# The scan stage's prefetch of `u_b` and `sres_b` gets semaphores of its own

## The diff under test

`u_b` and `sres_b` are loaded with a second rotating set `rY`. The wait before the closing operations of a real chunk is on that set; the wait at the start of a chunk (`ev_cur`) then counts `d_b`, `du_b`, `Bb_b` and, for real chunks, `Cb_b`. Order of issue, sizes and buffers of the loads are as they were.

```diff
+    rY = Rot(es, nc, "rY")
-    ROTS = [rA, rB, rSl]
+    ROTS = [rA, rB, rSl, rY]
...
+        yld_next = None
         for ch in range(NCH):
...
             if ch + 1 < NCH:
                 if ch + 1 == NRE:
+                    rY.begin()
                     syE.wait_ge(cL.sem, a2st['spill'])
-                    rB.dma(syE, out=sres_b[:], in_=sres_sp[NRE])
-                    rB.dma(syE, out=u_b[:], in_=u_sp[NRE])
+                    rY.dma(syE, out=sres_b[:], in_=sres_sp[NRE])
+                    rY.dma(syE, out=u_b[:], in_=u_sp[NRE])
+                    yld_next = rY.tok()
...
                     bchain(syE, Cb_b, NST, ch + 1)
             if real:
+                yld_cur = yld_next
                 ve.wait_ge(cT.sem, zmm_T)
-                ve.wait_ge(*ev_cur)
+                ve.wait_ge(*yld_cur)
...
                 if ch + 1 < NCH:
+                    rY.begin()
                     syE.wait_ge(cV.sem, cV.n)
-                    rB.dma(syE, out=u_b[:], in_=u_sp[ch + 1])
-                    rB.dma(syE, out=sres_b[:], in_=sres_sp[ch + 1])
+                    rY.dma(syE, out=u_b[:], in_=u_sp[ch + 1])
+                    rY.dma(syE, out=sres_b[:], in_=sres_sp[ch + 1])
+                    yld_next = rY.tok()
             if ch + 1 < NCH:
                 ev_next = rB.tok()
```

## The program it belongs to

```python
def step(h, inp):                       # one time step of the recurrence
    u_i, d_i, B_i, C_i = inp
    dA = jnp.exp(d_i[:, None, :] * A[None, :, None])
    h = h * dA + d_i[:, None, :] * B_i[:, :, None] * u_i[:, None, :]
    y_i = jnp.sum(h * C_i[:, :, None], axis=1)
    return (h, y_i)
_, ys = lax.scan(step, h0, xs)
y = ys.transpose(1, 0, 2) + xi * D_param
y = y * jax.nn.silu(res)
```

## Baseline

| | us |
|---|---|
| median of 2 runs | 8172.7 (8159.39 and 8186.02) |
| the profiled execution, its own time | 8199.83 |
| its span, slowest core (core 3) | 8198.3 |
| spans of the eight cores | 8097.2 to 8198.3 |
| VectorE busy | 4786.6 (58%) |
| TensorE busy | 3811.0 (46%) |
| ScalarE busy | 1401.1 (17%) |

### Its profile

How to read it: one execution, slowest core, us unless ns; L and a number is a source line. 1 busy time by engine, 2 the same in 40 slices (tenths; PEclk the granted TensorE clock), 3 DMA queues, 4 the chain that set the end, 5 groups by cost and what they waited for, 6 DMA issues and landing times.

```text
span 8198.3 us, 43746 instructions; the slowest of 8 cores (8097.2 to 8198.3 us)
## 1 busy us (share of the span) xinstructions
PE 3811.0 (46%) x16512; PEld 2024.5 (25%) x16512; DVE 4786.6 (58%) x1408; ACT 1401.1 (17%) x1270; POOL 247.3 (3%) x252
## 2 busy tenths in 40 slices
PE   3887343233233300535344343535345558676766
PEld 2766232222222200212111121212111123232322
DVE  1211087688778886969778696969773322322222
ACT  0111032233223331211112121211110000000000
POOL 0000000000000000000000000000000000000000
PEclk9998676666666655767666676767677779888888
DMA  6434777766786623031220303031212167576665
GB/s 99 116 107 121 114 115 108 118 94 103 109 121 98 102 56 61 5 62 24 43 35 31 67 0 67 6 61 24 42 31 68 47 115 136 109 127 118 119 125 101
DMA packets 469388, 657.57 MB, mean 80 GB/s; under 512 B 34014, under 2 KB 362078, under 8 KB 448174
## 3 DMA queue, kind: packets, MB, share of 16 engines
q0 software_dynamic: 380816, 352.01, 28.2%
q1 hardware_dynamic: 88366, 302.77, 16.3%
HBM read 813.27 MB, written 134.87 MB: 116 GB/s over the span
## 4 chain that ended last, share of the span: by engine, by line
DVE 54%; DMA 19%; PE 15%; another core or an unknown queue 6%; SPq 3%; issue 2%; ACT 1%; DVEq 0%; ACTq 0%; POOLq 0%; POOL 0%
DVE h_b L121 27%; DVE dBu L121 14%; DMA wr<-WrT 9%; DVE y_acc L121 8%; PE PP L993 3%; SPq L97 3%; PE PP L412 2%; DMA sres_b<-sres_sp 2%; PE PP L467 1%; DMA wr<-WsT 1%; PE PP L814 1%; PE PP L427 1%; DMA gbc_b<-gbc_b 1%; DMA Cb_b<-W_dt 1%
## 5 line engine op out<-in xcount | busy, mean ns | idle before, releaser
L121 DVE TENSOR_TENSOR_SCAN h_b<-dAb,dBu 128x4112 f32<-128x4112 f32 x256 | 2233.6, 8725 | 91.7 <-ACT dBu L121 64.3
L712 PE MATMUL PP<-y_acc,sid 128*128 128x512 f32 x2048 | 1195.8, 749 | 1988.5 <-DVE y_acc L121 1988.5
L563 PE MATMUL PP<-y_acc,Cb_b 128*128 128x256 bf16 x4096 | 678.1, 337 | 1435.7 <-DMA Cb_b<-W_dt 843.5
L712 PEld LDWEIGHTS PP<-y_acc,sid 128*128 128x128 f32 x2048 | 488.5, 246 | 2695.2 <-issue 2695.2
L121 DVE TENSOR_TENSOR dBu<-du_b,Bb_b 128x4096 f32<-128x4096 f32 x256 | 1132.9, 4425 | 26.7
L121 ACT ACTIVATE dAb<-d_b,A_bc 128x4096 f32<-128x4096 f32 x256 | 950.6, 3713 | 976.4 <-DMA sres_b<-sres_sp 575.9
L993 PE MATMUL PP<-ue,wr 128*128 128x512 bf16 x4096 | 932.8, 391 | 218.3 <-DVE ue L121 110.3
L563 PEld LDWEIGHTS PP<-y_acc,Cb_b 128*128 128x128 bf16 x4096 | 483.9, 120 | 1606.5 <-issue 1463.8
L121 DVE TENSOR_TENSOR du_b<-d_b,du_b 128x4096 f32<-128x4096 f32 x16 | 70.8, 4426 | 988.7 <-DMA Bb_b<-bc_hbm 536.7
L993 PEld LDWEIGHTS PP<-ue,wr 128*128 128x128 bf16 x4096 | 406.7, 100 | 746.0 <-issue 298.6
L121 DVE TENSOR_TENSOR y_acc<-h_b,Cb_b 128x4096 f32<-128x4096 f32 x128 | 566.5, 4426 | 13.7 <-DVE h_b L121 0.5
(11 more groups left out here) (104 smaller groups left out, 1972.0 us busy)
## 6 DMA issues: line engine op xcount, KB each, us to landing
Cb_b<-W_dt POOLq DMA_DIRECT2D x128, 1024.0 KB, 12.0
wr<-WrT POOLq DMA_DIRECT2D x64, 2048.0 KB, 15.1
u_sp<-u_b SPq DMA_DIRECT2D x20, 2048.0 KB, 6.7
d_sp<-sres_b POOLq DMA_DIRECT2D x16, 2048.0 KB, 10.1
d_b<-d_sp SPq DMA_DIRECT2D x16, 2048.0 KB, 10.8
du_b<-u_sp SPq DMA_DIRECT2D x16, 2048.0 KB, 11.4
Bb_b<-bc_hbm SPq DMA_DIRECT2D x16, 2048.0 KB, 59.4
u_b<-u_sp SPq DMA_DIRECT2D x12, 2048.0 KB, 49.7
```

The costliest lines, as they stand in the source:

```text
L121: inst = fn(*a, **k)
L563: cT.inc(te.matmul(pb[bb][:, 0:TA], slab[:, kt * 256 + i * 128: kt * 256 + (i + 1) * 128], xib2[:, kt * TA:(kt + 1) * TA], start=(kt == 0) ...
L712: cT.inc(te.matmul(PP[:, zb * 512:(zb + 1) * 512], sid128[:], y_acc[:, zb * 512:(zb + 1) * 512], start=(n == 0), stop=(n == NST - 1)), 1 i ...
```

## Expected

VectorE was taken to set the time, standing still 381.0 us at seven boundaries until `sres_b` landed. Saving 7 x 9.2 = 64 us would take 8172.7 to about 8108 us, range 8075 to 8145 us.

## On the chip

Run time went down by 1.8%.

| | before | after |
|---|---|---|
| median, us | 8197.18 (10 runs) | 8052.81 (11 runs) |
| lowest and highest, us | 8159.39 to 8272.1 | 8013.15 to 8087.71 |
| profiled execution, slowest core, us | 8198.3 | 8060.9 |
| spans of the eight cores, us | 8097.2 to 8198.3 | 7955.8 to 8060.9 |
| VectorE busy on that core, us | 4786.6 | 4786.7 |

The ratio of the time after to the time before is 0.9823, with a 95% interval of 0.9797 to 0.9849: 1.8% faster, about 144 us between the medians, where 64 us had been forecast. The interval has 0.98 inside it, so the runs do not say on which side of 2% the gain lies. The forecast started from 8172.7 us, the median of two runs; that of ten is 24.5 us higher, so the two gains, 64 and 144 us, are the fair comparison, and not the two times. VectorE's busy time is the same, so all of the gain is waiting that went away.

A forecast was written before the change was run, and what follows sets the result against it.

The forecast's parts named there:

- nothing new would be waited for: At the seven boundaries: no operation added, load order and sizes kept, `u_b` and `sres_b` needed only a whole chunk later.
- the eighth wait: Ahead of the first real chunk: 71.0 us, already ends with `Cb_b`, issued last there; the change leaves it alone.
- The sum: Over the seven boundaries between real chunks: 7 x 9.2 = 64 us saved, 0.8%.
- the 9.2 us of a boundary: Saving per boundary: 11.6 us at the longest wait, less 2.4 us because the mean wait is shorter.
- The strongest way to a slower time: At each boundary, `Cb_b` stretched past `sres_b`'s present landing by another 11 us or so: about 8250 us; slower by over 2%: 2%.

## Review

### Why the prediction was right in its direction and too small in its size

Three words for what follows. A boundary is the place between two real chunks, seven in all, where VectorE stands still until the loads for the next chunk are there. The landing of a load is the time from its issue to its arrival. The offset of a pair is the time by which one of two neighbouring cores (0 and 1, 2 and 3, and so on) issues its `Cb_b` at a boundary later than the other; the earlier one is called the leader, the other the follower.

**What was right.** The prediction held that the time is set, at each of the seven boundaries, by VectorE waiting for `sres_b`, that the change would shift this wait to `Cb_b`, and that nothing new would be waited for. The profile after shows this: `Cb_b` ends all eight waits, VectorE's busy time is 4786.7 us (4786.6 before), and the seven waits fell from 381.0 to 243.8 us on the slowest core, by 137.2 us, where its span became 137.4 us shorter. That the eighth wait, ahead of the first real chunk, would stay was right too (71.0 and 74.4 us).

**The step that failed.** The sum took `Cb_b` to land as late as it had before, 68.1 us after its issue, at each of the seven boundaries: 9.2 us saved each, 64 us in all. For the first boundary that is nearly right: on the slowest core the landing was 71.3 us and the wait 7.7 us shorter (53.93 to 46.18), and over the eight cores 11.2 us shorter (53.1 to 41.9). From there the landing fell at every boundary, to 43.2 us at the last, and the mean wait to 17.7 us. The term that was mis-sized is thus the 9.2 us of a boundary: it measured 19.6 us on the mean of the seven on the slowest core (137.2 / 7). A landing time was treated as a property of the load. It is one of the load and of what the neighbouring core does at the same time.

**The main cause of the measured gain.** It has two parts. The fixed part is the shorter list of loads to wait for, which is had at the first boundary already; the other is that the two cores of a pair drift apart, so that `Cb_b` lands earlier at each boundary. Over the eight cores the sum of the seven waits fell by 164.4 us on the mean (370.3 to 205.9): 7 x 11.2 = 78 us are the fixed part and 86 us the drift. On the slowest core it is 7 x 7.7 = 54 us and 83 us of the 137.2: the fixed part is near the 64 us forecast, and the drift was not in the sum. The chain is this:

1. `Bb_b` and `Cb_b` are broadcasts, in which every partition gets a copy of the same rows. While both cores of a pair load theirs, each gets about 43 GB/s; with the other core quiet, one gets 79 to 90. Beside the other core's `u_b` and `sres_b`, at 350 and 355 GB/s, a broadcast got 44 to 53.
2. The pair reaches each boundary with an offset. Before, it stays at 24 to 28 us, and at the boundary looked at the follower spends 17 x 3 = 51 us near 42 GB/s.
3. After the change the leader starts its next chunk while its `u_b` and `sres_b` are still under way (on core 2 at the last boundary VectorE went on at 5633.9 us, and they landed at 5641.1 and 5646.9). They hold back the broadcasts of the follower, which does wait for them. In the changed kernel the follower waits 3.9 us longer than the leader on the mean, and the offset grows by about as much at each boundary, from 25.1 to 49.7 us.
4. At 50 us the broadcasts hardly meet: at the last boundary core 3 issued its `Bb_b` 4.6 us before core 2's `Cb_b` had landed. On core 3, the slowest, 6 us near 50 GB/s are left, and they lie beside the leader's `u_b` and `sres_b`.

In the kernel before, the leader's two loads are slowed by the other core's `Cb_b` in turn (240 to 399 GB/s on the leader, 426 to 437 on the follower, whose leader is done by then), and the leader waits for them. Leader and follower wait equally long there (52.6 and 53.2 us on the mean of the seven), and the offset stands still. That these two delays are what cancels is read from the rates; no run took them apart.

**What shows it.** With the two loads issued 89.4 us into the next chunk, out of the way of the other core's `Cb_b`, and the same list of waits as in the change, the offset stayed at 20 to 26 us, `Cb_b` never landed in under 59 us on the slowest core, and the kernel took 0.9885 of the time before instead of 0.9823 (the two intervals just touch, so the offset and the landings show it more firmly than the time). With the old waits kept and 4 MB of useless copies added behind `sres_b` at each boundary, the offset grew from 24 to 69 us, the mean wait fell from 61.4 to 26 us, and the kernel was *faster* than before, 0.9891 (0.9857 to 0.9926). With `sres_b` alone out of the wait, the offset grew by 10 us and the ratio was 0.9915. The drift is no accident of the profiled executions. Over all executions the two cores of a pair ended this far apart: 50 to 62 us in the changed kernel, 19 to 25 with the loads issued late, 53 to 78 with the copies added, 33 to 52 with `sres_b` alone taken out, and 20 to 42 in the kernel before. The drift is thus made by traffic which its own core does not wait for, and in the kernel with the added copies, where work was only added, it was worth 1.1%, the cost of the copies already paid.

**The danger that was named.** The strongest way to a slower time was held to be `Cb_b` stretched by the loads behind it. Such a stretching is there, but across cores, and it pays: it costs the follower 4 us at a boundary and returns more at all later ones, since the overlap shrinks.

**What stays open.** The shared thing that halves the broadcasts' rate is not identified. The Trainium skill says in "HBM Reference", Specifications, that the two cores of a pair share the bandwidth of one memory domain, at about 358 GB/s each when both stream. That it is the pair which shares agrees with the trace, but the halving happens at 83 against 43 GB/s, far below that figure, so plain bandwidth does not explain it; plain loads in the same profiles reach 426 to 437 GB/s with the other core quiet. Nor is it a fixed rate that the pair's broadcasts divide: one broadcast beside plain loads is halved too. Whether the small packets or the repeated reading of the same rows matter was not tried.

### What to carry to other kernels

Before a landing time read in one trace is used as a constant, ask what else was moving when it was measured, on the neighbouring core too: lay the issue times of the same load on both cores of a pair side by side and look at the GB/s slices of each. In this kernel, where all cores run the same program and load in bursts, two cores that reached their bursts 50 to 70 us apart waited less than two that reached them 20 to 28 us apart. A wait taken out of the path started such a drift, and moving its loads to a quieter place stopped it. A load that nothing waits for should be judged by whom it holds back, not by its own core's idle time.

### What was not expected of the hardware

- Broadcast loads of 2048 KB in packets of 1 KB run at 79 to 90 GB/s when the neighbouring core is quiet, at about 43 GB/s when it loads its own, and at 44 to 53 when it runs plain loads. With two of them under way on one core the sum was the same (86 to 94 GB/s on core 2 from 5594 to 5606 us, after). Plain loads of the same size reach 426 to 437 GB/s.
- Adding 7 x 4 MB of useless copies on each core made the kernel 1.1% faster (ratio 0.9891, 0.9857 to 0.9926).
- The offset settles by itself, on the mean of the four pairs: near 26 us with the waits of before, near 20 with the two loads issued late, near 68 with the added copies; in the changed kernel it was still growing, at 49.7 us, when the chunks ended.
- The chain of the profile after names these waits "another core or an unknown queue", while the view of the waits names `Cb_b`. At the first boundary between real chunks, after, core 3:

```profile
3555.51 46.02 another core or an unknown queue
```

The timeline has the same 46.18 us as a wait for `Cb_b`.
